# Two loops written out, the first mixture taken part by part, and products of zeros re-placed, in an eight-core audio tower

**Profiler page.** One profiled execution on the slowest core, in us unless ns is written; L12 is line 12 of the kernel. 1 busy time (PEld: TensorE's weight loads), 2 busy tenths in 40 slices (PEclk: granted clock), 3 DMA queues, 4 the chain that ended last, 5 costly groups with the idle time before them and its releaser, 6 DMA issues. The chain is left out here.

```text
span 1937.9 us, 33761 instructions; the slowest of 8 cores (1922.0 to 1937.9 us)
## 1 busy us (share of the span) xinstructions
PE 1655.9 (85%) x9180; PEld 1181.4 (61%) x9180; DVE 1107.4 (57%) x3667; ACT 762.5 (39%) x1503; POOL 124.1 (6%) x367
## 2 busy tenths in 40 slices
PE   2799998789997899998739988997997999777887
PEld 2475576565576566667426665665665666665755
DVE  3745446645345444534578856865884886444444
ACT  2325532325531233321316645654653654223232
POOL 1110010100010000000010000000100010000100
PEclk9989998989888899998969999999999999888898
DMA  5200000000001300000000021021002102100000
GB/s 145 72 1 2 1 1 1 1 1 1 1 1 48 135 1 1 1 1 1 1 10 24 1 105 34 1 98 40 1 1 105 33 2 104 51 21 10 1 1 3
DMA packets 14470, 51.49 MB, mean 27 GB/s; under 512 B 2344, under 2 KB 7208, under 8 KB 12360
## 3 DMA queue, kind: packets, MB, share of 16 engines
q1 hardware_dynamic: 14280, 49.22, 8.0%
HBM read 43.02 MB, written 0.10 MB: 22 GB/s over the span
## 5 line engine op out<-in xcount | busy, mean ns | idle before, releaser
L2195 PE MATMUL psum<-hidden,tables 128*128 128x372 f32 x1024 | 402.6, 476 | 2.0 <-DVE hidden L2235 2.0
L404 PE MATMUL psum<-nothing_bf,ident_bf 124*124 124x248 bf16 x2181 | 288.7, 299 | 99.8 <-PEq L389 81.2
L404 PEld LDWEIGHTS psum<-nothing_bf,ident_bf 124*124 124x124 bf16 x2181 | 273.3, 154 | 111.9 <-issue 111.7
L2205 ACT ACTIVATE hidden<-psum 128x372 f32<-128x372 f32 x512 | 245.8, 482 | 168.3 <-PE psum L2179 151.5
L2179 PE MATMUL psum<-score_parts,pair_of_keys 128*128 128x372 f32 x512 | 308.0, 605 | 0.0
L2235 DVE SCALAR_TENSOR_TENSOR hidden<-psum,hidden 128x372 f32<-128x372 f32 x512 | 270.3, 540 | 58.6 <-ACT hidden L2205 53.5
L2195 PEld LDWEIGHTS psum<-hidden,tables 128*128 128x128 f32 x1024 | 182.9, 189 | 65.6 <-issue 5.8
L2179 PEld LDWEIGHTS psum<-score_parts,pair_of_keys 128*128 128x128 f32 x512 | 96.7, 189 | 59.5
L398 ACT ACT_TABLE_LOAD x48 | 61.6, 1283 | 139.4 <-PEq L389 139.3
L1611 DVE TENSOR_TENSOR expert_hidden<-expert_hidden,psum 128x372 f32<-128x372 f32 x144 | 75.6, 542 | 62.6 <-ACT expert_hidden L1594 62.3
L1594 ACT ACTIVATE expert_hidden<-psum,weights_sequences 128x372 f32<-128x372 f32 x144 | 77.9, 571 | 55.8 <-PE psum L1547 55.5
(11 more groups left out here) (501 smaller groups left out, 2649.3 us busy)
## 6 DMA issues: line engine op xcount, KB each, us to landing
tables<-in_tables SPq DMA_DIRECT2D x10, 2048.0 KB, 12.2
windows<-in_x SPq DMA_DIRECT2D x12, 504.0 KB
score_parts<-score_parts SPq DMA_DIRECT2D x64, 93.0 KB, 2.2
key_head_weights<-in_head_weights SPq DMA_DIRECT2D x10, 288.0 KB, 12.1
layer_weights<-in_layers SPq DMA_DIRECT2D x5, 480.0 KB, 3.5
tables<-in_pack_late SPq DMA_DIRECT2D x1, 1872.0 KB, 7.5
weights_own<-in_pack_own SPq DMA_DIRECT2D x1, 1692.0 KB, 13.6
weights_heads<-in_pack_heads SPq DMA_DIRECT2D x1, 1352.0 KB, 8.0
```

Of the source, the lines that this page charges most:

```text
L404: pe.matmul(self.bank(bank)[0:P, 0:2 * P], self.identb[:, :], self.still[:, :], start=True, stop=True)
L2195: pe.matmul(KV(u), self.TABLES[u // 2][:, 128 * c:128 * c + 128], PK(m), start=(c == 0), stop=(c == NC - 1)).then_inc(s["pv_ready"], 1)
L2205: act.activation(E(n), Z(n), ACT.Exp).then_inc(s["exp_ready"], 1)
```

**Starting point.**

| | us |
|---|---|
| median of 3 runs (1935.12 to 1937.85) | 1936.9 |
| the profiled execution's own time | 1939.4 |
| its span, slowest core | 1937.9 |
| TensorE busy in it | 1655.9 (85%) |
| VectorE busy | 1107.4 (57%) |
| ScalarE busy | 762.5 (39%) |
| products of zeros (L404), busy | 288.7, 2181 of them |
| mean granted TensorE clock, 8 cores | 0.927 to 0.936 |

**Reference program.**

```python
# first mixture: one shared expert and 8 routed ones (top 2), 64 -> 256 -> 64
shared = gelu(x @ W1s + b1s) @ W2s + b2s
mask = top-2 softmax gates of x @ Wr
h = gelu(einsum('bsd,edf->bsef', x, W1p) + b1p)
routed = einsum('bsed,bse->bsd', einsum('bsef,efd->bsed', h, W2p) + b2p, mask)
return shared + routed
...
# product keys: 8 heads, 64 x 64 keys each
kv_scores, indices = _pk(x, Wq_pk, pk_keys)          # best 16 pairs of keys
k = einsum('bnhk,bnhkd->bnhd', kv_scores, keys_table[ind])
v = einsum('bnhk,bnhkd->bnhd', kv_scores, values_table[ind])
out = causal softmax attention of q, k, v, per head
...
# inner transformer, 4 layers of linear attention and a feed-forward part
for i in range(DEPTH):
    x = x + _linear_attn(_layernorm(x, ln1_g[i], ln1_b[i]), ...)
    x = x + (gelu(_layernorm(x, ln2_g[i], ln2_b[i]) @ W1[i] + b1[i]) @ W2[i] + b2[i])
```

**Modification.** The two hardware loops become Python loops, so that each turn has its own instructions and each load a fixed address. The first mixture gets a function of its own, `gated_mixture`: its parts are outermost (all experts of one part, then the next), the hidden products use 4 banks in place of 2, units go in batches of 2 pairs with the output products of the batch before behind each, the hidden values have 8 slots in place of 6, and a part is copied out while the next one runs. The calls of `keep` are added, moved, lengthened or shortened one by one.

```diff
-    @contextmanager
-    def loop(self, n, holds=None):
...
-        with self.nc.Fori(0, n) as i:
...
-                self.keep(pe, idle)
+                self.keep(pe, idle if turned is not None or parts is not None else idle - 0.8)
...
                 weigh((N - 2, N - 1))
+                self.keep(pe, 0.8, 0)
                 unturn(self.seqs - 1)
-                self.keep(pe, 1.2, 0)
+                self.keep(pe, 1.6, 0)
...
-                self.keep(pe, 4.3 + 0.26 * nt)
+                self.keep(pe, 3.9 + 0.26 * nt)
...
                       .then_inc(s["turned"], 1)
+                self.keep(pe, 1.3)
...
+                pe.wait_ge(s["copied_d"], 2)
+                self.keep(pe, 1.2, 0)
                 for g, (j, q) in enumerate(work):
...
                 last.then_inc(s["pv_ready"], 1)
+                self.keep(pe, 3.0)
...
+                self.keep(pe, 0.8, 1)
                 pe.wait_ge(s["copied_a"], (len(ends) + 1) // 2)
...
+    def gated_mixture(self, into, src, gate, hidden, hidden_bias, out_w, bias, experts, parts):
...
+        np_, slots = len(parts), 8
+        N = 2 * np_ * experts
+        per_part = 2 * experts
+        split = lambda n: (n // 2 % experts, n // per_part, n % 2)
...
+        U = lambda n: self.bank(n % 4)[:, 0:w(n)]
+        B = lambda j: self.bank(4 + j % 2)[:, 0:w(2 * j)]
+        O = lambda h: self.bank(6 + h % 2)[:, 0:parts[h][1]]
...
+        batches = [list(range(a, min(a + 2, pairs))) for a in range(0, pairs, 2)]
+        END = 8
+        ended_at = {min(per_part * (h + 1) + END, N): h for h in range(np_)}
...
+                for i in range(len(batches) + 1):
+                    if i < len(batches):
+                        for j in batches[i]:
+                            first(2 * j)
+                            spread(j)
+                            first(2 * j + 1)
+                    if i >= 1:
+                        pe.wait_ge(s["hidden_used"], 2 * batches[i - 1][-1] + 2)
+                        for j in batches[i - 1]:
+                            e, h, _ = split(2 * j)
+                            if e == 0:
+                                biases(h)
+                            second(j)
+                for h in range(np_):
+                    if h == np_ - 1:
+                        self.keep(pe, 0.8, 2)
+                    pe.wait_ge(s[copied(h)], h // 2 + 1)
+                    for t in range(parts[h][0] // P, (parts[h][0] + parts[h][1]) // P):
+                        pe.matmul(self.bank(t // NT)[0:P, D * (t % NT):D * (t % NT) + D], self.QT[:, P * t:P * t + P],
+                                  self.w("two_eyes"), start=True, stop=True).then_inc(s["turned"], 1)
...
-        self.mixture(self.H, xs, (lambda e: self.EYES[:, e, :], gates), 128,
+        self.gated_mixture(self.H, xs, (lambda e: self.EYES[:, e, :], gates),
...
-                self.keep(pe, 11.8)
+                self.keep(pe, 12.6)
...
-                self.keep(pe, 0.7)
+                self.keep(pe, 1.0)
...
-        self.softmax_block(self.GL.rearrange("p t (n e) -> p (t n) e", e=NE), NT * NH, NE, after=mix, idle=6.8)
+        self.softmax_block(self.GL.rearrange("p t (n e) -> p (t n) e", e=NE), NT * NH, NE, after=mix, idle=5.8)
...
-        self.softmax_block(self.GL2b, NT, NH, after=out, idle=3.0)
+        self.softmax_block(self.GL2b, NT, NH, after=out, idle=2.3)
...
-                self.keep(pe, 5.2)
+                self.keep(pe, 4.4)
...
-        with self.loop(PKH // 2, holds=ACT.Exp) as g:
+        for g in range(PKH // 2):
             self.key_pair(g)
...
                 last.then_inc(s["keys_turned"], 1)
+                self.keep(pe, 0.5)
                 pe.wait_ge(s["keys_copied"], 1)
...
                 last.then_inc(s["prod_ready"], 1)
+                self.keep(pe, 0.5)
                 pe.wait_ge(s["normed"], 1)
...
                 pe.matmul(self.bank(2)[0:D, 0:D], self.CT, W[0:D, 192:256], start=True, stop=True).then_inc(s["prod_ready"], 1)
+                self.keep(pe, 0.7)
                 pe.wait_ge(s["out_done"], 2)
...
-        with self.loop(DEPTH // 2) as g:
+        for g in range(DEPTH // 2):
             self.inner_layer(g * 2, 0)
             self.inner_layer(g * 2 + 1, 1)
...
-    t.HB = t.sb("expert_hidden", [128, 6, WIDE])
+    t.HB = t.sb("expert_hidden", [128, 8, WIDE])
```

More of the change, by code:

```diff
@@ L404, in keep @@
             pe.matmul(self.bank(bank)[0:P, 0:2 * P], self.identb[:, :], self.still[:, :], start=True, stop=True)
-    @contextmanager
-    def loop(self, n, holds=None):
-        turn = self.s.turn
-        assert holds is None or self.func == holds
-        with self.nc.Fori(0, n) as i:
[L412 to L417, removed]
     def chain(self, engine, sem):
@@ L1628, in _, with first, spread, biases @@
                                            self.bank(a // NT)[0:P, 0:n * D].rearrange("p (t d) -> p t d", d=D), ALU.add))
+    def gated_mixture(self, into, src, gate, hidden, hidden_bias, out_w, bias, experts, parts):
+        s, nt = self.s, into.shape[1]
+        np_, slots = len(parts), 8
+        N = 2 * np_ * experts
+        per_part = 2 * experts
+        split = lambda n: (n // 2 % experts, n // per_part, n % 2)
+        w = lambda n: parts[n // per_part][1]
+        U = lambda n: self.bank(n % 4)[:, 0:w(n)]
+        B = lambda j: self.bank(4 + j % 2)[:, 0:w(2 * j)]
+        O = lambda h: self.bank(6 + h % 2)[:, 0:parts[h][1]]
+        G = lambda n: self.HB[:, n % slots, 0:w(n)]
+        cols = lambda h: slice(parts[h][0], parts[h][0] + parts[h][1])
+        pairs = N // 2
+        batches = [list(range(a, min(a + 2, pairs))) for a in range(0, pairs, 2)]
+        END = 8
+        ended_at = {min(per_part * (h + 1) + END, N): h for h in range(np_)}
+        assert len(ended_at) == np_
+        copied = lambda h: ("copied_a", "copied_d")[h % 2]
+        with self.block() as block:
+            @block.tensor
+            def _(pe):
+                def first(n):
+                    e, h, c = split(n)
+                    if n >= 4:
+                        pe.wait_ge(s["hidden_act"], n - 3)
+                    for k, wt in enumerate(hidden(e, c)):
+                        last = pe.matmul(U(n), wt, src[:, cols(h)], start=(k == 0), stop=(k == 1))
+                    last.then_inc(s["hidden_ready"], 1)
+                def spread(j):
+                    e, h, _ = split(2 * j)
+                    if j >= 2:
+                        pe.wait_ge(s["hidden_used"], 2 * j - 2)
+                    pe.matmul(B(j), gate[0](e), gate[1][:, cols(h)], start=True, stop=True).then_inc(s["scores_ready"], 1)
+                def biases(h):
+                    if h >= 2:
+                        pe.wait_ge(s[copied(h)], h // 2)
+                    for i, b in enumerate(bias[0]):
+                        pe.matmul(O(h)[0:D], b, bias[1][:, cols(h)], start=(i == 0), stop=False, skip_group_check=True)
+                def second(j):
+                    for n in (2 * j, 2 * j + 1):
+                        e, h, c = split(n)
+                        pe.matmul(O(h)[D * c:D * c + D], out_w(e, c), G(n), start=(e == 0 and c == 1), stop=(e == experts - 1),
+                                  skip_group_check=True).then_inc(s["pv_ready"], 1)
+                for i in range(len(batches) + 1):
[7 more added lines that the diff above has]
+                        for j in batches[i - 1]:
+                            e, h, _ = split(2 * j)
+                            if e == 0:
[8 more added lines that the diff above has]
+                                  self.w("two_eyes"), start=True, stop=True).then_inc(s["turned"], 1)
+            @block.scalar
+            def _(act):
+                self.tables(act, ACT.Gelu)
+                for n in range(N + 1):
+                    if n in ended_at and ended_at[n] % 2 == 0:
+                        h = ended_at[n]
+                        act.wait_ge(s["pv_ready"], per_part * (h + 1))
+                        act.activation(self.QT[:, cols(h)], O(h), ACT.Copy).then_inc(s["copied_a"], 1)
+                    if n == N:
+                        break
+                    e, h, c = split(n)
+                    act.wait_ge(s["hidden_ready"], n + 1)
+                    if n >= slots:
+                        act.wait_ge(s["pv_ready"], n - slots + 1)
+                    act.activation(G(n), U(n), ACT.Gelu, bias=hidden_bias(e, c)).then_inc(s["hidden_act"], 1)
+            @block.vector
+            def _(dve):
+                link = self.chain(dve, s["step_dve"])
+                for n in range(N + 1):
+                    if n in ended_at and ended_at[n] % 2:
+                        h = ended_at[n]
+                        dve.wait_ge(s["pv_ready"], per_part * (h + 1))
+                        dve.tensor_copy(self.QT[:, cols(h)], O(h)).then_inc(s["copied_d"], 1)
+                    if n == N:
+                        break
+                    dve.wait_ge(s["hidden_act"], n + 1)
```

(12 more changed lines are left out.)

**Effect.** The kernel now needs 3.4% less time.

The changed kernel takes 1872.1 us (median of 4 runs, 1865.8 to 1874.5) against 1937.4: ratio 0.966, interval 0.9634 to 0.9686, so about 65 us less.

What follows compares the result with a forecast made beforehand. The prediction took TensorE to set the mixture's pace and loop turns to leave it paused, then at a lower clock. Loops 17, mixture 11 and zeros 3 made 31 us off 1936.9, so 1906 us, between 1890 and 1921.

Steps and rivals of the forecast that it cites:

- Zeros: Products of zeros, mostly in TensorE's idle time: shorter ones start successors sooner, added ones hold the clock up; 3 us.
- Loops: Three key-pair turns and one inner-loop turn, written out: 14 us of pause and 3 us of low clock, 17 us.
- The inner loop's turn: The one turn of the inner layers' loop: written out, like a plain block end, 3.6 us less.
- Mixture: First mixture, two passes: fewer changes between product kinds save 0.13 us a pair, plus the end; 11 us.
- The 1 us at the end: End of a mixture pass: 1 us saved because three of four parts are already copied out.
- The strongest way to a slower kernel: Mixture and turns: output products wait for VectorE, zeros overrun, turns fetch fresh instructions; about 1950 us, chance of slower 0.06.

**Why the prediction was wrong: the products of zeros were worth 28 us, not 3.**

**Zeros, forecast at 3 us: wrong, and the main cause of the miss.** The forecast put them in TensorE's idle time. It named both ways in which they can act, an earlier start of the successor and a higher clock, and counted 3 us for them without working out either. With the products of zeros alone changed, loops and mixture as before, the kernel's ratio to before was 0.9856 (0.9783 to 0.9929), about 28 us, at a granted clock of 0.951 to 0.956 in place of 0.927 to 0.936. They act through TensorE's clock. An inner layer's attention shows it, in the timeline of before on its slowest core:

```profile
1712.97 0.88 PE L2345 MATMUL psum<-y_of_part,inner_queries_values 124*64 124x64 f32 x12 [0.81 <-DVE y_of_part L2308]
1714.65 1.42 PE L2349 MATMUL psum<-weights_shared,inner_queries_values 124*64 124x124 f32 x6 [0.80 <-DVE inner_queries_values L2312]
1716.01 0.47 PE L2352 MATMUL psum<-layer_weights,context_t 64*64 64x64 f32 x2
1717.47 2.71 PE L2357 MATMUL psum<-context_out,hidden_of_part 65*124 65x64 f32 x12 [0.99 <-DVE context_out L2321]
```

and of after, likewise:

```profile
1647.02 0.88 PE L2445 MATMUL psum<-y_of_part,inner_queries_values 124*64 124x64 f32 x12 [0.24 <-DVE y_of_part L2407]
1647.83 0.64 PE L404 MATMUL psum<-nothing_bf,ident_bf 124*124 124x248 bf16 x4
1648.69 0.80 PE L2450 MATMUL psum<-weights_shared,inner_queries_values 124*64 124x124 f32 x6 [0.23 <-DVE inner_queries_values L2411]
1649.42 0.32 PE L2453 MATMUL psum<-layer_weights,context_t 64*64 64x64 f32 x2
1649.68 0.85 PE L404 MATMUL psum<-nothing_bf,ident_bf 124*124 124x248 bf16 x6
1650.89 1.48 PE L2459 MATMUL psum<-context_out,hidden_of_part 65*124 65x64 f32 x12 [0.36 <-DVE context_out L2420]
```

Before, waits of 0.8 to 1.0 us stand between short groups of products, and the transposes take 1.42 us and the output products 2.71. After, zeros fill part of each wait, and the same products take 0.80 and 1.48 us; the stretch falls from 11.96 to 10.11 us at a granted clock of 1.00 against 0.73. With the products of zeros alone changed it also takes 10.1 us at 1.00, in all four layers; with the loops alone written out, 10.7 to 12.0 us at 0.71 to 0.89. These products stand on the path: in before VectorE waits 1.22 us for the transposes and 3.18 us for the output products.

The clock also decides whether zeros that were there already fit their wait. In the layer's norm 34 products of zeros precede six transposes that need VectorE's result. VectorE's last step and the transposes in before, then in after:

```profile
1763.93 0.56 DVE L497 TENSOR_TENSOR xn_of_part<-xn_of_part,layer_weights 124x384 f32<-124x384 f32 x1
1766.43 0.80 PE L536 MATMUL psum<-weights_shared,xn_of_part 124*64 124x124 f32 x6
```

```profile
1694.03 0.56 DVE L484 TENSOR_TENSOR xn_of_part<-xn_of_part,layer_weights 124x384 f32<-124x384 f32 x1
1694.73 0.98 PE L523 MATMUL psum<-weights_shared,xn_of_part 124*64 124x124 f32 x6 [0.87 <-DVE xn_of_part L484]
```

Of the gain of the zeros most is the added ones: with the five places that were shortened left as they were, the stretches outside the key pairs lost 26.4 us by the medians of the cores; with all of the edits to the zeros, 31.4 us.

**Loops, forecast at 17 us: the mechanism right, the size a little low.** It was argued that a turn of the key-pair loop has a pause that a plain block end has not, and that a low clock follows it: the granted clock was 0.50 over the eight products behind the first turn of before, and 1.00 over those of after. Across the first turn TensorE's idle time fell from 5.07 to 0.93 us, 4.1 where 3.6, read at the second turn, was forecast, and the eight products behind it from 5.30 to 2.74 us, 2.6 where 1 was counted. That is 6.7 us at this turn and some 20 us for three. The inner loop's turn gave about 0.5 us where 3.6 was put down: its pause was taken from the other loop and not read. There VectorE's wait was 0.87 us, and 0.40 with the loops alone written out. With the loops alone written out the ratio was 0.9899 (0.9826 to 0.9973), about 20 us.

**Mixture, forecast at 11 us: near for the order, in part by luck, but it left out the clock at a pass's start and end.** With the mixture alone changed the kernel's ratio was 0.9882 (0.9825 to 0.9940), about 23 us. A batch of two pairs fell by 0.35 us where 0.26 was forecast, 6.3 us for the 18 of a pass in place of 4.7. The 1 us at the end did not come: from the last hidden product to the next table load it is 7.5 us before, where the end ran at the full clock, and 7.6 after. A pass took 67.1 us in the changed kernel; the old order took 72.9 to 73.0 us where it ran at the full clock, so the order as such gives 5.9 us a pass and 11.8 for two, near the forecast because the two errors nearly cancel. But a pass of before took 74.3 or 77.2 us: its first 8 us had a granted clock of 0.79 or 0.57, and in the passes of 77.2 us the last 9 had 0.73 as well. The two passes together lost 17.3 us, and 16.5 with the mixture alone changed: there the first 8 us still had 0.79, but a pass took only 67.4 to 67.7 us. With the products of zeros alone changed the two passes lost 5.6 us, so zeros and new order overlap here by some 5 us.

**The strongest way to a slower kernel.** It was that output products wait for VectorE between batches and that written-out turns stall for fresh code. Neither came: a pair takes 1.645 us, not 2.0, and a written-out turn 0.40 us from VectorE's end to TensorE's start, though between the first and the third turn 13 packets of fresh code come on queue 8.

**The sum.** By runs, loops (20), mixture (23) and zeros (28) alone give 71 us, against 65 together; the intervals of the three reach some 11 to 14 us to either side, and about 5 us of overlap lie in the mixture. The eight cores, whose slowest sets the time, also lie closer together: spans of 1922.0 to 1937.9 us in the profiled execution before, 1858.5 to 1864.2 after, and 10.9 to 11.9 us apart in the other three executions of the changed kernel.

**What to carry to other kernels.**

Where TensorE's mean granted clock is below 1, list the stretches by clock before judging filler products: in the inner layers here, stretches with waits of 0.8 to 1.0 us between short dependent products had a granted clock of 0.73, and six transposes took 1.42 us in place of 0.80; they lay on the path, so the price was on the path too. Not every such wait does it (of 1.64 and 1.65 us at one place in two kernels, one had a low clock behind it), so read the clock and not the wait. Judge such fillers in sets and on all cores, by the slowest: 1.3 us of them at one place shortened the mixture's two passes by 4 us and, in the one run made, left the whole where it was. A pause at the turn of a hardware loop should be looked at with the packets of the code queue beside it, before the loop is blamed and before it is kept.

**What the runs showed of the hardware that was not expected.**

A turn of the same hardware loop paused TensorE for 4.2 to 5.3 us or, where no low-clock spell lay across it, for 1.4 to 1.5 us, depending on where its code lay. With 49 products of zeros put at the start of the program, where TensorE idles 18.64 us in before, so that all its later code lies 98 instructions further on, the turns had 1.42 to 1.49 us of idle time in place of 5 (0.8 across a low-clock spell), and the queue that loads TensorE's code moved 60 packets of 16 KB in place of 87, none of them during the three turns: the loop's code was no longer loaded anew. The kernel as a whole gained about 9 us by it. From one turn to the next the kernel before loads 9 packets, and the one with its code moved none. By which rule a place keeps its code is open; a written-out turn has no branch back, and took 0.92 to 1.08 us on every core of the two kernels that have it.

The same kernel has its low-clock spells at other places on other cores. The first mixture pass of before took 77.2 us on most cores and 74.3 on some, and after the code was moved two cores spent 164.2 us on their second pair, where most others spent 158.3 to 158.4. What sets these spells off is not settled here.
